# A new fixed order of steps and PSUM banks for a four-layer graph network on eight cores

### Which function is being tuned?

```python
for f in (L0, L1, L2, L3):
    h = jnp.maximum(_layernorm(x, axis=-1), 0.0)
    x = x + f(h, adj, ...)

# L0, twice: softmax of h h^T, times adj, renormalised; upper, diagonal and lower parts
u = jnp.einsum('bid,bjd->bij', h, h) / temper
a = jax.nn.softmax(u, axis=-1)
delta = a * adjacency_matrix
attn = delta / (jnp.sum(delta, axis=-1, keepdims=True) + 1e-10)
ctx = einsum(attn * upper, h @ wl.T + b_l) + diag(attn) * (h @ ws.T + b_s) + einsum(attn * lower, h @ wr.T + b_r)
h = relu(layer_norm(ctx) * g + beta)

# L1: 12 heads of 32, softmax of q k^T / sqrt(32) + beta * adj where adj > 0, times v

# L2, twice: u = h m_left^T on and above the diagonal, h m_right^T below it, both masked
delta_exp_u = jnp.exp(u) * adj
attention = delta_exp_u / (jnp.sum(delta_exp_u, axis=2, keepdims=True) + 1e-10)
h = relu(layer_norm(attention @ h_lin) * ln_a + ln_b)

# L3: 12 heads, softmax of q k^T * 384 ** -0.5 + adj, times v, then @ Wo.T + bo
```

### Which lines change?

The set of steps is the same, and so is the code that carries each one out. All five lists get a new order, and the steps of TensorE get other PSUM banks. In the loads the first weight (`ldw.0.0`) stands at the head, the input of pair 1 ahead of that of pair 0, and `ldr.1.0` (row vectors) at the end. ScalarE and VectorE split weight 0 before they touch an input. `ldw.7.0`, `ldw.8.0` and `ldw.13.0`, `ldw.16.0` also change places. At the end the two graphs of the last pair no longer alternate in the steps el, pv and wf, but follow one after the other. The diff, with the lists of ScalarE, VectorE and GpSimd cut to their ends:

```diff
--- before.py
+++ after.py
@@ SCHEDULE @@
 SCHEDULE = {
     "sync": (
-        "ldx.0.0 ldb.0.0 ldt.0.2 lda.0.0 ldw.1.0 lda.0.3 ldx.0.2 lda.0.2 ldw.0.0 ldx.0.1 ldw.2.0 ldr.0.0 ldr.1.0 ldt.0.1 "
-        "ldx.0.3 lda.0.1 ldw.4.0 ldt.0.3 ldw.3.0 ldt.0.0 ldw.5.0 tr01.2.0 tr00.2.0 tr02.2.0 tr11.2.0 tr12.2.0 tr10.2.0 "
-        "tr00.2.1 tr11.2.1 tr12.2.1 tr02.2.1 tr10.2.1 tr01.2.1 tr00.2.2 tr01.2.2 tr02.2.2 tr12.2.2 tr11.2.2 tr10.2.2 "
-        "tr01.2.3 tr11.2.3 tr02.2.3 tr10.2.3 tr00.2.3 tr12.2.3 tr01.5.0 tr10.5.0 tr11.5.0 tr00.5.0 tr12.5.0 tr02.5.0 "
-        "tr02.5.1 tr12.5.1 tr11.5.1 tr01.5.1 tr00.5.1 tr10.5.1 st1.5.0 tr00.5.2 tr12.5.2 tr10.5.2 tr01.5.2 tr11.5.2 "
-        "tr02.5.2 tr12.5.3 tr11.5.3 tr01.5.3 tr02.5.3 tr00.5.3 tr10.5.3 st1.5.2 st0.5.0 st1.5.1 st0.5.1 st0.5.3 st0.5.2 "
-        "st1.5.3"
+        "ldw.0.0 ldx.0.1 ldx.0.0 ldx.0.3 lda.0.0 ldb.0.0 lda.0.2 ldw.2.0 ldw.1.0 ldr.0.0 lda.0.1 ldx.0.2 ldw.3.0 lda.0.3 "
+        "ldt.0.1 ldw.4.0 ldt.0.2 ldt.0.3 ldt.0.0 ldw.5.0 ldr.1.0 tr00.2.0 tr01.2.0 tr12.2.0 tr02.2.0 tr11.2.0 tr10.2.0 "
+        "tr11.2.1 tr02.2.1 tr10.2.1 tr01.2.1 tr00.2.1 tr12.2.1 tr00.2.2 tr01.2.2 tr02.2.2 tr11.2.2 tr10.2.2 tr12.2.2 "
+        "tr00.2.3 tr10.2.3 tr12.2.3 tr02.2.3 tr01.2.3 tr11.2.3 tr10.5.0 tr01.5.0 tr02.5.0 tr12.5.0 tr11.5.0 tr00.5.0 "
+        "tr02.5.1 tr12.5.1 tr10.5.1 tr11.5.1 tr00.5.1 tr01.5.1 tr10.5.2 tr12.5.2 tr11.5.2 tr02.5.2 tr01.5.2 tr00.5.2 "
+        "st1.5.0 tr11.5.3 tr12.5.3 tr10.5.3 st0.5.0 tr00.5.3 tr02.5.3 tr01.5.3 st0.5.1 st1.5.2 st1.5.1 st0.5.2 st1.5.3 "
+        "st0.5.3"
     ),
     "tensor": (
-        "T.0.0@01 u.0.0@0 hr.0.0@12 hl.0.0@34 A.0.0@0 T.0.1@56 hs.0.0@34 hl.0.1@56 u.0.1@0 T.0.2@12 hr.0.1@56 cx.0.0@34 "
-        "hs.0.1@56 u.0.2@3 hl.0.2@12 A.0.1@0 T.1.0@45 hr.0.2@67 cx.0.1@12 T.0.3@45 u.1.0@0 hl.1.0@12 hr.1.0@67 hs.0.2@12 "
-        "A.0.2@3 hl.0.3@45 T.1.1@12 hs.1.0@67 A.1.0@0 u.0.3@4 hr.0.3@56 u.1.1@0 A.0.3@4 cx.1.0@56 hl.1.1@12 cx.0.2@56 "
-        "hs.0.3@12 hr.1.1@45 cx.0.3@01 A.1.1@4 T.1.2@56 hs.1.1@23 cx.1.1@01 hl.1.2@45 T.1.3@01 T.2.0@23 hr.1.2@45 u.1.2@6 "
-        "hl.1.3@01 u.1.3@4 hs.1.2@23 A.1.2@6 q.2.0@01 k.2.0@23 T.2.1@45 A.1.3@0 cx.1.2@67 hs.1.3@12 hr.1.3@34 "
-        "sc0.2.0@0567 q.2.1@34 sc1.2.0@0567 cx.1.3@34 v.2.0@12 k.2.1@34 v.2.1@56 T.2.2@34 pv0.2.0@1 q.2.2@23 sc0.2.1@4567 "
-        "k.2.2@23 pv1.2.0@4 sc1.2.1@1567 T.2.3@23 v.2.2@01 q.2.3@23 sc1.2.2@4567 k.2.3@23 T.3.0@45 sc0.2.2@0167 pv1.2.1@2 "
-        "ml.3.0@34 pv0.2.1@0 mr.3.0@56 hh.3.0@01 u.3.0@5 sc0.2.3@0126 v.2.3@34 T.3.1@01 sc1.2.3@2567 pv0.2.2@0 pv1.2.2@1 "
-        "A.3.0@2 mr.3.1@56 ml.3.1@34 cx.3.0@12 hh.3.1@56 u.3.1@3 T.3.2@45 pv0.2.3@6 T.4.0@01 pv1.2.3@2 ml.3.2@45 "
-        "mr.3.2@01 A.3.1@3 mr.4.0@67 cx.3.1@23 ml.4.0@45 hh.3.2@67 u.3.2@0 T.3.3@67 T.4.1@34 u.4.0@5 hh.4.0@67 mr.4.1@23 "
-        "A.3.2@0 A.4.0@6 hh.3.3@45 ml.3.3@67 cx.3.2@12 mr.3.3@34 ml.4.1@56 cx.4.0@01 T.4.2@23 u.3.3@4 u.4.1@5 hh.4.1@23 "
-        "mr.4.2@01 A.4.1@4 A.3.3@5 ml.4.2@23 hh.4.2@67 cx.3.3@12 T.5.0@34 cx.4.1@56 u.4.2@7 k.5.0@34 T.4.3@01 A.4.2@5 "
-        "q.5.0@67 cx.4.2@45 ml.4.3@01 sc0.5.0@2367 mr.4.3@01 T.5.1@23 sc1.5.0@4567 u.4.3@0 hh.4.3@45 q.5.1@12 A.4.3@0 "
-        "k.5.1@34 cx.4.3@56 v.5.0@01 sc1.5.1@2347 v.5.1@01 T.5.2@23 sc0.5.1@4567 pv0.5.0@0 pv1.5.0@1 q.5.2@23 k.5.2@45 "
-        "v.5.2@67 OT1.5.0@2 sc0.5.2@1345 OT0.5.0@0 T.5.3@67 wo1.5.0@2 sc1.5.2@1345 q.5.3@67 pv1.5.1@1 pv0.5.1@3 k.5.3@45 "
-        "OT0.5.1@3 OT1.5.1@1 sc1.5.3@4567 v.5.3@23 sc0.5.3@4567 wo0.5.1@0 pv1.5.2@4 pv0.5.2@5 wo1.5.1@1 wo0.5.0@6 "
-        "OT0.5.2@4 OT1.5.2@5 wo1.5.2@5 wo0.5.2@4 pv0.5.3@6 pv1.5.3@4 OT0.5.3@6 OT1.5.3@4 wo0.5.3@6 wo1.5.3@4"
+        "T.0.1@01 T.0.0@23 u.0.1@0 hl.0.1@45 u.0.0@2 hl.0.0@67 hr.0.0@34 A.0.0@2 hs.0.0@01 T.0.2@34 hr.0.1@56 A.0.1@7 "
+        "hs.0.1@01 u.0.2@7 cx.0.0@23 hl.0.2@45 cx.0.1@23 hr.0.2@01 T.1.0@45 hs.0.2@23 T.0.3@67 A.0.2@4 hl.1.0@01 T.1.1@56 "
+        "u.0.3@7 u.1.0@2 cx.0.2@01 hr.1.0@34 hl.0.3@01 u.1.1@3 A.1.0@2 hl.1.1@45 hr.0.3@01 T.1.2@34 A.1.1@2 A.0.3@7 "
+        "hr.1.1@56 hs.1.0@01 u.1.2@3 cx.1.0@45 hs.0.3@01 hl.1.2@45 A.1.2@3 cx.0.3@01 hs.1.1@45 hr.1.2@01 cx.1.1@23 "
+        "T.1.3@01 hs.1.2@67 T.2.0@23 cx.1.2@45 u.1.3@0 q.2.0@12 hl.1.3@34 A.1.3@0 k.2.0@12 hr.1.3@34 hs.1.3@12 "
+        "sc0.2.0@0345 T.2.1@67 sc1.2.0@0345 q.2.1@67 k.2.1@34 cx.1.3@56 v.2.0@01 T.2.2@45 v.2.1@67 sc1.2.1@2345 q.2.2@01 "
+        "sc0.2.1@2345 pv0.2.0@0 pv1.2.0@1 k.2.2@23 v.2.2@45 T.2.3@67 q.2.3@67 sc0.2.2@2345 T.3.0@01 k.2.3@67 sc1.2.2@2345 "
+        "hh.3.0@01 pv1.2.1@6 pv0.2.1@7 sc0.2.3@2345 ml.3.0@01 mr.3.0@67 sc1.2.3@2345 v.2.3@01 pv0.2.2@2 T.3.1@34 "
+        "pv1.2.2@5 u.3.0@6 mr.3.1@23 ml.3.1@45 A.3.0@0 hh.3.1@67 cx.3.0@01 T.3.2@23 u.3.1@6 ml.3.2@23 pv0.2.3@0 T.4.0@45 "
+        "pv1.2.3@1 A.3.1@6 mr.3.2@23 cx.3.1@45 mr.4.0@67 ml.4.0@01 hh.3.2@23 u.3.2@0 T.3.3@45 hh.4.0@67 T.4.1@12 u.4.0@3 "
+        "A.3.2@0 hh.3.3@45 cx.3.2@67 ml.4.1@01 A.4.0@3 ml.3.3@45 T.4.2@67 cx.4.0@01 mr.3.3@23 mr.4.1@45 mr.4.2@23 u.3.3@0 "
+        "u.4.1@1 ml.4.2@45 hh.4.1@67 A.3.3@0 hh.4.2@45 cx.3.3@01 T.5.0@23 A.4.1@4 u.4.2@5 cx.4.1@67 q.5.0@23 A.4.2@5 "
+        "T.4.3@01 k.5.0@45 cx.4.2@67 mr.4.3@01 hh.4.3@23 sc0.5.0@0145 ml.4.3@67 T.5.1@23 sc1.5.0@0145 u.4.3@6 k.5.1@23 "
+        "v.5.0@01 A.4.3@6 q.5.1@45 cx.4.3@67 v.5.1@01 sc0.5.1@2345 T.5.2@01 sc1.5.1@2345 k.5.2@01 pv1.5.0@6 pv0.5.0@2 "
+        "q.5.2@34 v.5.2@01 OT1.5.0@2 OT0.5.0@6 sc1.5.2@3457 wo1.5.0@2 T.5.3@01 pv1.5.1@3 sc0.5.2@2457 k.5.3@01 q.5.3@45 "
+        "pv0.5.1@2 OT1.5.1@3 sc1.5.3@0145 v.5.3@67 sc0.5.3@0145 wo0.5.0@2 OT0.5.1@6 pv1.5.2@7 pv0.5.2@0 wo1.5.1@3 "
+        "wo0.5.1@6 OT1.5.2@2 OT0.5.2@0 pv1.5.3@6 wo0.5.2@0 wo1.5.2@3 OT1.5.3@6 pv0.5.3@2 OT0.5.3@2 wo1.5.3@6 wo0.5.3@2"
     ),
     "scalar": (
-        "ln.0.0 Th.0.0 wh.1.0 wh.0.0 un.0.0 ue.0.0 wh.2.0 ln.0.1 rs.0.0 ln.0.2 Ah.0.0 hlh.0.0 Th.0.1 wh.4.0 hrh.0.0 "
-        "wh.3.0 un.0.1 hlh.0.1 Th.0.2 rs.1.0 ue.0.1 ldw.6.0 wh.5.0 hrh.0.1 zy.0.0 wh.6.0 Ah.0.1 ldw.7.0 un.0.2 gn.1.0 "
-        "ue.0.2 ldw.8.0 Th.1.0 ln.0.3 hlh.0.2 wh.7.0 Th.0.3 un.1.0 ue.1.0 ldw.9.0 hlh.1.0 wh.8.0 hrh.0.2 zy.0.1 Ah.0.2 "
...
+        "wh.0.0 ln.0.1 ln.0.0 Th.0.1 Th.0.0 wh.2.0 un.0.1 wh.1.0 ue.0.1 rs.0.0 un.0.0 ue.0.0 hlh.0.1 hlh.0.0 ln.0.2 "
+        "Ah.0.0 wh.4.0 wh.3.0 hrh.0.0 Ah.0.1 Th.0.2 ldw.7.0 ldw.6.0 wh.5.0 ldw.8.0 un.0.2 ue.0.2 hrh.0.1 ln.0.3 wh.7.0 "
+        "wh.6.0 wh.8.0 zy.0.0 hlh.0.2 gn.1.0 Th.1.0 hrh.0.2 Ah.0.2 Th.0.3 ldw.9.0 zy.0.1 rs.1.0 gn.1.1 un.0.3 Th.1.1 "
...
     ),
     "vector": (
-        "x0.0.0 xa.0.0 sb1.2.3 Tl.0.0 be.0.0 wl.1.0 um.0.0 x0.0.2 sm1.0.0 x0.0.1 sb2.2.3 xa.0.2 xa.0.1 sm2.0.0 wl.0.0 "
-        "as.3.2 sm3.0.0 sb1.2.0 sm4.0.0 sb2.2.0 wl.2.0 sb1.2.2 hlb.0.0 x0.0.3 as.3.1 xa.0.3 Al.0.0 Tl.0.1 hrb.0.0 dg.0.0 "
-        "wl.4.0 hlb.0.1 um.0.1 wl.3.0 hsb.0.0 Tl.0.2 hrb.0.1 sm1.0.1 sm2.0.1 sb2.2.2 cc.0.0 cb.0.0 sm3.0.1 ca.0.0 hsb.0.1 "
...
-        "Ol1.5.1 ab10.5.3 pr0.5.2 ab00.5.3 pr1.5.2 pf0.5.2 pf1.5.2 pn0.5.2 pn1.5.2 vb.5.3 wf1.5.1 Ol1.5.2 wf0.5.1 Ol0.5.2 "
-        "wf1.5.2 wf0.5.0 wf0.5.2 pr0.5.3 pf0.5.3 pn0.5.3 pr1.5.3 pf1.5.3 pn1.5.3 Ol0.5.3 Ol1.5.3 wf0.5.3 wf1.5.3"
+        "wl.0.0 x0.0.1 xa.0.1 x0.0.0 xa.0.0 x0.0.3 be.0.0 sb1.2.2 xa.0.3 Tl.0.1 sb1.2.0 sb2.2.0 Tl.0.0 sb2.2.2 um.0.1 "
+        "wl.2.0 wl.1.0 sm1.0.1 um.0.0 sm2.0.1 hlb.0.1 x0.0.2 sm3.0.1 xa.0.2 sm1.0.0 hlb.0.0 sb1.2.1 sm2.0.0 sm4.0.1 "
+        "sm3.0.0 sm4.0.0 dg.0.0 hrb.0.0 wl.4.0 wl.3.0 hsb.0.0 as.3.0 Al.0.0 Al.0.1 Tl.0.2 dg.0.1 wl.5.0 um.0.2 hrb.0.1 "
...
+        "Ol0.5.2 Ol1.5.2 wf1.5.1 pr1.5.3 pf1.5.3 pn1.5.3 wf1.5.2 Ol1.5.3 pr0.5.3 pf0.5.3 pn0.5.3 wf0.5.2 Ol0.5.3 wf1.5.3 "
+        "wf0.5.3"
     ),
     "gpsimd": (
-        "xv.0.0 xp.0.0 xs.0.0 xv.0.1 xv.0.2 xp.0.1 xp.0.2 xs.0.2 xs.0.1 hll.0.0 xv.0.3 am.0.0 hrl.0.0 xp.0.3 hll.0.1 "
-        "hrl.0.1 cv.0.0 cp.0.0 zs.0.0 xs.0.3 am.0.1 hll.0.2 cv.0.1 hll.1.0 cp.0.1 zs.0.1 hrl.0.2 hrl.1.0 hll.0.3 am.0.2 "
...
-        "cp.4.3 xs.5.2 zs.4.3 vw.5.0 zg.4.3 zo.4.3 el12.5.1 xv.5.3 xp.5.3 xs.5.3 el00.5.1 el02.5.1 el01.5.1 el11.5.1 "
-        "el10.5.1 vw.5.1 vw.5.2 el00.5.2 el11.5.2 el12.5.2 el10.5.2 el01.5.2 el02.5.2 xb.5.3 xb.5.2 el11.5.3 el12.5.3 "
-        "el01.5.3 el02.5.3 el00.5.3 el10.5.3 vw.5.3"
+        "xv.0.1 xp.0.1 xs.0.1 xv.0.0 xp.0.0 xs.0.0 xv.0.3 xp.0.3 xv.0.2 xp.0.2 xs.0.2 hll.0.1 hll.0.0 hrl.0.0 xs.0.3 "
+        "am.0.0 am.0.1 hrl.0.1 cv.0.0 cp.0.0 zs.0.0 hll.0.2 cv.0.1 cp.0.1 zs.0.1 hrl.0.2 am.0.2 hll.1.0 cv.0.2 cp.0.2 "
...
+        "cv.4.3 vw.5.0 cp.4.3 zs.4.3 zg.4.3 zo.4.3 el02.5.1 el12.5.1 el10.5.1 xv.5.3 el11.5.1 xp.5.3 xs.5.3 vw.5.1 "
+        "el01.5.1 el00.5.1 xb.5.2 xb.5.1 el10.5.2 el12.5.2 el11.5.2 el02.5.2 el01.5.2 el00.5.2 vw.5.2 el11.5.3 el12.5.3 "
+        "el10.5.3 vw.5.3 el00.5.3 el02.5.3 el01.5.3 xb.5.3"
     ),
 }
```

### Where does the old version spend its time?

One profiled execution on the slowest core, in us unless ns is written; L12 is line 12 of the kernel. 1 busy time (PEld: TensorE's weight loads), 2 busy tenths in 40 slices (PEclk: granted clock), 3 DMA queues, 4 the chain that ended last, 5 costly groups with the idle time before them and its releaser, 6 DMA issues.

```text
span 397.3 us, 9020 instructions; the slowest of 8 cores (391.5 to 397.3 us)
## 1 busy us (share of the span) xinstructions
PE 340.8 (86%) x3440; PEld 249.8 (63%) x3440; DVE 288.2 (73%) x938; ACT 247.0 (62%) x529; POOL 249.0 (63%) x277
## 2 busy tenths in 40 slices
PE   0659989999899995977986979999999799987786
PEld 0436666666577663745755768777878676865554
DVE  1657978897788894656975546656687998997964
ACT  2455484755474567597887744525547696987970
POOL 3057655878679899686595705304747779673870
PEclk9988999999999996889996989999999999998989
DMA  7990132400112230549064950010000016085674
GB/s 160 281 311 31 60 121 61 142 38 1 18 62 61 61 70 12 118 120 143 3 119 42 165 116 1 2 28 14 2 0 2 2 28 132 4 122 108 115 145 153
DMA packets 57499, 31.53 MB, mean 79 GB/s; under 512 B 51696, under 2 KB 54000, under 8 KB 57456
## 3 DMA queue, kind: packets, MB, share of 16 engines
q1 hardware_dynamic: 55008, 21.91, 27.4%
q10 hardware_dynamic: 2448, 9.05, 7.4%
HBM read 16.79 MB, written 1.57 MB: 46 GB/s over the span
## 4 chain that ended last, share of the span: by engine, by line
PE 27%; POOL 10%; DVE 7%; ACT 6%; DMA 4%; issue 3%; SPq 1%; ACTq 0%; DVEq 0%; POOLq 0%
PE psum L965 9%; PE psum L967 8%; PE psum L966 8%; DMA eT<-e 4%; POOL e L547 3%; ACT scores L933 2%; DVE scores L766 2%; PE psum L993 2%; POOL rstd L485 1%; POOL x_cur L521 1%; SPq L432 1%; ACT e L822 1%; POOL shift L492 1%; ACT hT_hi L822 1%; POOL val_lo L553 1%
## 5 line engine op out<-in xcount | busy, mean ns | idle before, releaser
L965 PE MATMUL psum<-w_hi,hT_hi 128*128 128x384 f16 x264 | 88.9, 337 | 8.5 <-DVE max_h L766 2.7
L966 PE MATMUL psum<-w_lo,hT_hi 128*128 128x384 f16 x264 | 88.8, 336 | 0.0
L967 PE MATMUL psum<-w_hi,hT_lo 128*128 128x384 f16 x264 | 88.6, 335 | 0.0
L965 PE MATMUL psum<-hT_hi,w_hi 128*128 128x256 f16 x288 | 81.3, 282 | 3.7 <-DVE p_lo L570 1.3
L966 PE MATMUL psum<-hT_lo,w_hi 128*128 128x256 f16 x288 | 81.1, 281 | 0.0
L967 PE MATMUL psum<-hT_hi,w_lo 128*128 128x256 f16 x288 | 80.9, 281 | 0.0
L547 POOL TENSOR_TENSOR e<-scores,e 128x512 f16<-128x512 f32 x48 | 55.5, 1168 | 15.0 <-ACT e L822 14.6
L933 ACT ACTIVATE scores<-scores,max_h 128x128 f32<-128x128 f32 x192 | 59.9, 390 | 1.7 <-DVE abs_h L774 1.5
L541 POOL TENSOR_TENSOR p_lo<-work,p_hi 128x768 f16<-128x768 f32 x24 | 40.7, 1695 | 25.1 <-ACT p_hi L822 24.9
L619 DVE SCALAR_TENSOR_TENSOR work<-psum,row 128x768 f32<-128x768 f32 x36 | 34.3, 953 | 19.3 <-PE psum L967 12.3
L965 PEld LDWEIGHTS psum<-w_hi,hT_hi 128*128 128x128 f16 x264 | 26.6, 101 | 27.8 <-DVE max_h L766 3.2
(11 more groups left out here) (120 smaller groups left out, 873.1 us busy)
## 6 DMA issues: line engine op xcount, KB each, us to landing
stage_w<-weights ACTq DMA_DIRECT2D x13, 576.0 KB, 4.2
stage_w<-weights SPq DMA_DIRECT2D x6, 576.0 KB, 10.2
x_cur<-x SPq DMA_DIRECT2D x4, 384.0 KB, 9.8
out<-work SPq DMA_DIRECT2D x8, 192.0 KB, 2.1
row<-rows SPq DMA_DIRECT2D x1, 960.0 KB, 17.0
eT<-e SPq DMA_TRANSPOSE x48, 3.4
row<-rows SPq DMA_DIRECT2D x1, 576.0 KB, 14.2
row<-rows ACTq DMA_DIRECT2D x1, 576.0 KB, 3.7
```

What stands on the lines that cost most here:

```text
L965: nc.tensor.matmul(dst, lhs[0], rhs[0], start=first, stop=False)
L966: nc.tensor.matmul(dst, lhs[0], rhs[1], start=False, stop=False)
L967: return nc.tensor.matmul(dst, lhs[1], rhs[0], start=False, stop=last)
```

### How long did it take before?

| | |
|---|---|
| time, median of 3 (lowest, highest) | 401.55 us (397.76, 403.04) |
| the profiled execution's own time | 399.01 us |
| its span on the slowest core | 397.3 us (cores 391.5 to 397.3) |
| TensorE matmul busy | 340.8 us, 86% |
| VectorE busy | 288.2 us, 73% |
| GpSimd busy | 249.0 us, 63% |
| ScalarE busy | 247.0 us, 62% |
| mean granted TensorE clock, core 0 | 0.953 |
| chain that ended last | TensorE 27%, GpSimd 10%, VectorE 7%, ScalarE 6%, DMA 4% |

### What was expected?

TensorE was taken to bound the kernel, with 340.8 of 397.3 us in matmuls and only its idle time able to shrink. The terms +2.9 - 2.6 - 2 - 2, about -3.7 us, gave 398 us from 401.55, range 390 to 405.

### What happened to the run time?

Run time went down by 5.6%.

The new kernel takes 378.32 us (median of 4, 378.14 to 378.67), the old one beside it 401.25 us (median of 4, 397.76 to 403.04). The ratio is 0.944, 95% interval 0.9375 to 0.9504: faster by 5.6%, about 22.9 us. The profiled execution took 378.41 us, its span is 376.7 us.

A forecast was written before the change was run, and what follows sets the result against it.

The forecast's parts named there:

- The bound: Whole kernel: matmuls on TensorE take 340.8 of 397.3 us, none removed; only roughly 56 us of idle time can shrink.
- the 0.91 of the stretch: Middle, 180 to 220 us: TensorE is busy 31.7 of 40 us, at a granted clock of 0.91.
- The start: Kernel start: first transpose 2.9 us later, 2.6 us wait for weight 0's low part gone; comes out even.
- The middle: 180 to 220 us, waits for DMA transposes of exponentials (5.7 us over the kernel): grouping by graph saves 2 us.
- The end: Last 18 us, 12.3 us of them matmuls: staggered graphs overlap one's projection with the other's transposes, saving 2 us.
- The strongest other side: 12-head attention: late inputs and reused banks cost every stage some 4 us, 410 us; slower by over 2%: chance 0.11.

### Why was the prediction wrong, point by point?

It forecast 398 us, range 390 to 405, mostly within 2%. The kernel took 378.3 us against 401.25. The direction was right, the size was off by a factor of six.

**The bound.** It said that TensorE's matmuls (340.8 us) bound the kernel, that no work is removed, and that only the 56 us of idle time could shrink. The bound is right, the "only" is not: idle time shrank by 13.0 us, and the same 3440 matmuls took 7.6 us less, as the granted clock rose from 0.953 to 0.977. A long wait can be paid twice. In the old kernel TensorE is nearly idle from 151 to 155 us, and then runs at half clock (windows of core 0):

```profile
151.00:155.00 4.00, 0.42 (x2) 0.46 (x3) 1.82 (x2) 3.17 (x8) 3.65 (x7) 0.70 0.00 0
155.00:158.00 3.00, 2.13 (x43) 1.96 (x42) 1.03 (x3) 1.87 (x3) 2.86 (x2) 0.50 0.02 5
158.00:163.00 5.00, 5.00 (x25) 3.57 (x26) 2.76 (x5) 2.68 (x7) 4.33 (x3) 0.52 0.38 74
```

That is the lower of the two levels, 1.2 GHz, and the projection q.2.2 in it takes 5.5 us instead of 3.1. The Trainium skill says so too ("TensorE: Matmul & The Clock Gate", section "What's actually happening"): throttled is the default state, and activity releases it. The trace agrees, 0.50 to 0.52 from 155 to 163 us behind the idle. The new kernel pays this too, at another place: behind its wait of 3.6 us it runs at 0.56 to 0.58 from 130 to 138 us. The prediction had the 0.91 of the stretch before its eyes and priced no part of it.

**The start, forecast as even.** Two terms were summed: the first transpose 2.9 us later, the 2.6 us wait for the first weight's low part gone. The transpose came 4.5 us later (13.56 against 9.09 us): the landing of the weight, put near 5 us, was at 6.54, while its split (2.5 us) and the way from input to transpose (4.55 us) were as forecast. The wait went. But the sum ended too early: with two pairs and the weights at hand TensorE then hardly stops, 38.0 us of 40 busy from 20 to 60 us instead of 34.7, at a clock of 1.00 instead of 0.91. With everything up to 130 us put back to the old order the kernel took 384.7 us, which makes the start worth 6.4 us, up to 3 us of it a wait that this mixture of two orders adds; the new start alone gave 394.0 and 397.3 us, 4 to 7 us less than the old kernel.

**The middle, forecast as -2 us: the step that failed.** The prediction read the right stretch and the right waits (the DMA transposes of the exponentials, behind GpSimd's low parts), and then said "the same steps remain, so I expect no more". That is no bound: the same steps waited for each other. The new order from 130 us on, through L1 and L2, is the main cause of the measured outcome. With the old order kept up to 210 us the kernel took 400.2 us, with the old order kept only up to 130 us 384.7 us; with the new start, 394.0 and 397.3 us with the old middle against 378.3 us with the new. So 16 to 19 us of the 22.9 come from the new order of all engines behind the first 130 us (about 2 us of them from behind 230 us), to within what the cuts themselves cost, which is up to one wait of 5 us. The traces place them in both L1 and L2: of TensorE's steps, the first of L2 starts 9.8 us earlier than before, the first of L2's second layer 15.3 and the first of L3 20.4 us (medians of the eight cores). TensorE's idle time in front of the steps of L1, as a median of the eight cores, fell from 17.5 to 10.2 us, in front of those of L2 from 5.1 to 0.7. Two kinds of places in GpSimd's list stand behind the old waits. In one, a step that has to wait stands ahead of ready ones: GpSimd idled 21.9 us in front of its four residual additions of L1 (2.3 us in the new kernel), 8.1 us of that with the next step ready. In the other, a long step that nobody needs soon stands ahead of a small one: the longest wait of TensorE in L1, 4.04 us ahead of the half clock above, was for a small step behind a GpSimd that was busy 17.4 of 18 us, 1.8 us of it with an addition that nothing needed for another 27 us. Both kinds of wait are smaller or gone in the new kernel; that their removal gave the 16 to 19 us is read from the traces and not shown. Cause and effect are shown for one place of the first kind: with a single one of these additions put ahead of four other GpSimd steps in the new kernel it took 387.5 us, 9.1 us more, as GpSimd stood still for 5.95 us with ready work behind, and TensorE for 6.1 us. The Trainium skill names that property: in "Perfetto Trace Analysis", section "Tensor Engine Instruction (MATMUL, LD_WEIGHTS)", the vector, scalar and GpSimd engines are strict first-in, first-out queues, and the trace agrees, with those 5.95 us. How the 16 to 19 us are shared among the single steps that were moved, and what the new PSUM banks add by themselves, was not tried.

Single moves in GpSimd's list did not bring it: eight of them, in the old kernel, gave 1.4 us. TensorE's waits for the turned exponentials fell from 5.4 to 1.8 us, and its idle time in all stayed at 52.6 us (medians of the eight cores). The wait of 4.0 us stayed too, and whether a full new order of GpSimd alone would do more is open.

**The end, forecast as -2 us.** With the old order kept behind 230 us of the new one, the kernel took 380.3 us instead of 378.3. The size agrees, but by luck: the forecast laid it to the staggered last pair, and the 2.0 us were there before L3 began. From the first step of L3 to the last instruction the old kernel takes 103.2 us and the new one 102.7 (medians of the eight cores), so L3 and the staggered end together gave about 0.5 us. TensorE's idle time in L3 rose, from 9.7 to 10.9 us.

**The strongest other side** (410 us, because late inputs hold two engines and sc steps reuse four banks) did not come. In L1 the steps of the head scores do take the banks 2 to 5 again and again, but the waits for the masked maximum (max_h), which frees them, are 2.0 us in L1 of the new kernel and 2.3 us in the old.

### What carries over to other kernels?

When a change reorders a kernel whose busiest engine idles 56 of 397 us, the gain can reach past the waits that one can name, up to the idle time and the slow clock behind it. Look on every in-order engine, also on those that are not the bottleneck, for steps that wait at its head while ready work stands behind them, and for long steps that nobody needs soon ahead of small ones that the busiest engine waits for. Don't take an engine's idle time in front of a step for the cost of that step: here 21.9 us of idle held ready work up for 8.1. One step moved can cost 9 us, and eight moves in one list gained 1.4, so measure a move by the end time and not by the wait it removes. To find where a reordering pays, cut both schedules at a few moments and join them (here it placed 16 of 23 us), and look for the wait that the join adds.

### What was not expected of the hardware?

Work delayed on GpSimd costs more than its own idle time: 5.95 us there became 6.1 us of idle TensorE, a stretch at a granted clock of 0.50, and 7.9 us of delay by the first step of L2's second layer (medians of the eight cores), 9.1 us in the time of the slowest core.

The same instruction now and then takes much longer than its median. GpSimd's residual addition has a median of 1812 ns and a longest of 2857 ns in the old kernel; VectorE's split of a weight a median of 1355 and a longest of 2732 ns. The traces show with what it collides, each other:

```profile
191.37 1.82 POOL L534 TENSOR_TENSOR x_cur<-x_cur,row 128x768 f32<-128x768 f32 x1
```

```profile
191.68 2.73 DVE L570 SCALAR_TENSOR_TENSOR w_lo<-stage_w,w_hi 128x1152 f16<-128x1152 f32 x1
```

The split starts 0.31 us into GpSimd's addition, which has 1.51 us to go, and takes 1.38 us more than its median. At 196.37 us GpSimd's residual addition starts 0.16 us into another split, which has 1.18 us to go, and takes 1.05 us more. All 127 GpSimd instructions of the old kernel's eight cores that are over 0.5 us longer than the median of their form, and all 88 of the new kernel's, overlap this split or VectorE's addition to x, which both read two tensors from SBUF. So it looks as if the second to start waits for the first; no run tests it. A list that is planned with median durations finds such a step late by over 1 us: the two above lie in the chain to the wait for eT at 212.6 us.
